# Candidate tables of the row picking moved from SBUF into the free half of the key scores' PSUM bank

## What was changed

`cand` moves from SBUF into columns 320 to 427 of PSUM bank 0, beside the 256 columns of key scores. The candidate numbers 0 to 53 (`iota`) get a second copy in columns 256 to 309 of that bank, written once in the setup, and the compare reads that copy. `pick`, the product's other input and every output of the three passes stay in SBUF. `sim_used` is raised by the product rather than by the first lists' index search, so the bank is held longer.

```diff
@@ -123,7 +123,6 @@
         half = sb("half", [P, 2, 2, TOPK])
         half_i = sb("half_i", [P, 2, TOPK], U32)
         rest = sb("rest", [P, 2, NKEY])
-        cand = sb("cand", [P, 2, NC])
         cand2 = sb("cand2", [P, NC])
         best = sb("best", [P, 2, NT, TOPK])
         nbest = sb("nbest", [P, 2, NT])
@@ -148,6 +147,8 @@
 
         bank = [ctx.enter_context(nc.psum_tensor(f"bank{i}", [P, 512], F32)) for i in range(8)]
         sim_ps = bank[0]
+        iota_ps = bank[0][:, 2 * NKEY:2 * NKEY + NC]
+        cand = bank[0][:, 3 * NKEY - 64:3 * NKEY - 64 + 2 * NC].rearrange("p (k c) -> p k c", k=2)
         hx_ps = msg_ps = up_ps = [bank[1], bank[2]]
         gate_ps = bank[1]
         kv_ps = bank[3]
@@ -722,8 +723,10 @@
             def query_keys():
                 dve.wait_ge(setup_mm, 2)
                 for q in range(4):
-                    last = V.tensor_copy(pk_w[:, q * 512:(q + 1) * 512], bank[PK_BANKS[q]][:, :])
-                last.then_inc(setup_cp, 1)
+                    c = mark(V.tensor_copy(pk_w[:, q * 512:(q + 1) * 512], bank[PK_BANKS[q]][:, :]))
+                after(c)
+                V.tensor_copy(iota_ps, iota[:, :]).then_inc(setup_cp, 1)
+                dve.wait_ge(setup_cp, 2)
 
             def statistics(f, n):
                 if n == 0:
@@ -886,11 +889,7 @@
                     after(c[p])
                     m[p] = mark(V.match_replace(rest[:, p, :], half[:, 0, p, 0:8], sim[p], LOWEST))
                 for p in range(2):
-                    ins = V.max_index(half_i[:, p, 0:8], half[:, 0, p, 0:8], sim[p])
-                    if p == 1:
-                        ins.then_inc(sim_used, 1)
-                    else:
-                        mark(ins)
+                    mark(V.max_index(half_i[:, p, 0:8], half[:, 0, p, 0:8], sim[p]))
                 for p in range(2):
                     after(m[p])
                     c[p] = mark(V.max(half[:, 0, p, 8:16], rest[:, p, :]))
@@ -926,12 +925,12 @@
                 dve.wait_ge(best_ready, n + 1)
 
                 shape = [P, TOPK, NC]
-                c = mark(V.tensor_tensor(pick[:, :, :], iota[:, :].unsqueeze(1).to_broadcast(shape),
+                c = mark(V.tensor_tensor(pick[:, :, :], iota_ps.unsqueeze(1).to_broadcast(shape),
                                          pos[:, :].unsqueeze(2).to_broadcast(shape), ALU.is_equal))
                 after(c)
-                c = mark(V.tensor_tensor(pick[:, :, :], pick[:, :, :],
-                                         cand[:, 1, :].unsqueeze(1).to_broadcast(shape), ALU.mult))
-                after(c)
+                V.tensor_tensor(pick[:, :, :], pick[:, :, :],
+                                cand[:, 1, :].unsqueeze(1).to_broadcast(shape), ALU.mult).then_inc(sim_used, 1)
+                dve.wait_ge(sim_used, n + 1)
                 c = mark(V.tensor_reduce(row_f[:, :], pick[:, :, :], AX.X, ALU.add))
                 after(c)
                 V.tensor_copy(row_i[:, par, t, :], row_f[:, :]).then_inc(row_ready, 1)
```

## The program it belongs to

```python
def _pk(x, Wq_pk, pk_keys):
    q = (x @ Wq_pk).reshape(b, n, P, HEADS, DIM_KEY).transpose(2, 0, 1, 3, 4)
    sim = jnp.einsum('pbnhd,pkhd->pbnhk', q, pk_keys)
    scores, idx = jax.lax.top_k(sim, PK_TOPK)            # 16 of 128, two sets
    index = idx[0][..., :, None] + idx[1][..., None, :] * NUM_KEYS
    score = scores[0][..., :, None] + scores[1][..., None, :]
    final_scores, pk_idx = jax.lax.top_k(score, FINAL_TOPK)       # 16 of the pairs
    final_indices = jnp.take_along_axis(index, pk_idx, axis=-1)   # the row picking
    return jax.nn.softmax(final_scores, axis=-1), final_indices
...
k = jnp.einsum('bnhk,bnhkd->bnhd', kv_scores, keys_table[ind])
v = jnp.einsum('bnhk,bnhkd->bnhd', kv_scores, values_table[ind])
```

## The kernel as it stood

| what | value |
|---|---|
| time, median of 3 runs (lowest to highest) | 10705.25 us (10703.8 to 10724.94) |
| span of the profiled execution | 10704.9 us |
| GpSimd (POOL) busy | 8057.5 us, 75% |
| TensorE (PE) busy | 7510.4 us, 70% |
| VectorE (DVE) busy | 5506.8 us, 51% |
| ScalarE (ACT) busy | 4098.3 us, 38% |
| chain that ended last | POOL 67%, issue 22%, PE 6%, DVE 2%, others 1% or less each |

### One profiled run, no edit

How to read it: one execution, slowest core, us unless ns; L and a number is a source line. 1 busy time by engine, 2 the same in 40 slices (tenths; PEclk the granted TensorE clock), 3 DMA queues, 4 the chain that set the end, 5 groups by cost and what they waited for, 6 DMA issues and landing times.

```text
span 10704.9 us, 113170 instructions
## 1 busy us (share of the span) xinstructions
PE 7510.4 (70%) x29040; PEld 5732.6 (54%) x29040; DVE 5506.8 (51%) x23698; ACT 4098.3 (38%) x12195; POOL 8057.5 (75%) x8202
## 2 busy tenths in 40 slices
PE   6776767677676776767767677676766767667666
PEld 4555555555555555555555455455555555555444
DVE  5555554555545555455554555545554555555543
ACT  3433433344343433433334334333433334334322
POOL 3777777777777777777777777777777777777777
PEclk7888888888888888888888888888888888888878
DMA  2333333333333333333333333333333333333333
GB/s 76 102 103 109 103 108 103 103 107 103 108 103 108 101 102 109 103 109 103 102 109 103 109 103 102 108 103 108 103 102 108 103 107 102 103 108 104 103 103 98
DMA packets 421129, 1111.26 MB, mean 104 GB/s; under 512 B 132627, under 2 KB 149523, under 8 KB 420116
## 3 DMA queue, kind: packets, MB, share of 16 engines
q0 software_dynamic: 393216, 1074.27, 35.2%
q1 hardware_dynamic: 27284, 29.64, 0.9%
HBM read 1099.19 MB, written 4.19 MB: 103 GB/s over the span
## 4 chain that ended last, share of the span: by engine, by line
POOL 67%; issue 22%; PE 6%; DVE 2%; ACT 1%; DMA 1%; POOLq 1%; SPq 0%; DVEq 0%; ACTq 0%
POOL rows L289 67%; PE bank L422 3%; DMA rows<-table,row_i 1%; PE bank L435 1%; PE bank L400 0%; ACT diag L619 0%; POOLq L286 0%; PE bank L368 0%; ACT L610 0%; PE bank L339 0%; ACT prob L632 0%; DVE yb L965 0%; PE bank L358 0%; PE bank L438 0%; DVE nrow L949 0%
## 5 line engine op out<-in xcount | busy, mean ns | idle before, releaser
L289 POOL DMA_INDIRECT rows<-table,row_i x8192 | 8056.2, 983 | 2629.3 <-issue 2613.2
L422 PE MATMUL bank<-rows,diag 128*128 128x256 f32 x16384 | 4647.1, 450 | 2067.9 <-DMA rows<-table,row_i 1965.3
L422 PEld LDWEIGHTS bank<-rows,diag 128*128 128x128 f32 x16384 | 3750.4, 232 | 2937.2 <-issue 2079.6
L619 ACT ACTIVATE diag<-ident,wgt 128x128 f32<-128x128 f32 x8192 | 2441.5, 389 | 3.4 <-DVE wgt L943 3.4
L625 ACT ACTIVATE kv<-bank 128x256 f32<-128x256 f32 x512 | 196.1, 383 | 4995.2 <-PE bank L422 4995.2
L883 DVE MAX8 half<-bank 128x8 f32<-128x128 f32 x1024 | 254.0, 289 | 2518.2 <-PE bank L410 2506.7
L435 PE MATMUL bank<-kT,qT 128*128 128x128 f32 (+3 forms) x1024 | 443.2, 520 | 170.7 <-DVE kT L961 170.7
L929 DVE TENSOR_TENSOR pick<-iota,pos 128x864 f32<-128x864 f32 x512 | 542.5, 1060 | 17.6
L932 DVE TENSOR_TENSOR pick<-pick,cand 128x864 f32<-128x864 f32 x512 | 542.2, 1059 | 17.8
L935 DVE TENSOR_REDUCE row_f<-pick 128x16 f32<-128x864 f32 x512 | 539.1, 1053 | 17.8
L632 ACT ACTIVATE prob<-bank,nrow 128x128 f32<-128x128 f32 (+3 forms) x512 | 270.1, 527 | 665.1 <-DVE nrow L949 665.1
(11 more groups left out here) (130 smaller groups left out, 7880.6 us busy)
## 6 DMA issues: line engine op xcount, KB each, us to landing
rows<-table,row_i POOLq DMA_INDIRECT x8192, 2.8
adj_sb<-adjT SPq DMA_DIRECT2D x16, 1024.0 KB
xb<-x_in SPq DMA_DIRECT2D x16, 256.0 KB, 2.9
out<-yb SPq DMA_DIRECT2D x15, 256.0 KB, 3.0
w_sb<-w SPq DMA_DIRECT2D x2, 1024.0 KB
rows<-wpkT SPq DMA_DIRECT2D x1, 512.0 KB
rows<-keysT SPq DMA_DIRECT2D x1, 512.0 KB
wq_sb<-wq SPq DMA_DIRECT2D x1, 512.0 KB
```

Of the source, the lines that this page charges most:

```text
L289: pool.indirect_dma_start(rows[:, GROUP * ring + k, :], None, table, bass.IndirectOffsetOnAxis(ap=row_i[:, par, t, GROUP * g + k:GROUP * g ...
L422: last = mm(kv_ps[:, 0:2 * D], diag[:, t % 2, k, :], rows[:, slot, :], start=(k == 0), stop=(k == TOPK - 1))
L619: last = A(diag[:, t % 2, k, :], ident[:, :], ACT.Copy, scale=wgt[:, par, t, k:k + 1])
```

## Measured

Change in run time: -2.6%.

The kernel after takes 10425.83 us (median of 4 runs, 10425.17 to 10427.86), against 10707.27 us of the kernel before over the runs made beside it: ratio 0.9737, 95% interval 0.9723 to 0.975. The span of the profiled execution is 10423.4 us, 281.5 us shorter than before.

What follows compares the result with a forecast made beforehand. The prediction took GpSimd's back-to-back gathers as the bound: 10705 us less 270 us of stalls behind compare and product gives 10435 us, range 10400 to 10490, with a floor of 10402 us if every stall went.

Steps and rivals of the forecast that it cites:

- The other stalls: Gathers stalled by passes that stay (masks' conversion, candidate sums): 33 us, expected to remain.
- GpSimd sets the end: GpSimd's 8192 gathers run back to back, mean 0.983 us busy with 0.30 us of issue between, and set the end.
- Two SBUF inputs, and not the output or the broadcast reads: Compare and product stall gathers through their second SBUF input; the stall vanishes with it, 270 us off GpSimd.
- strongest rival: Stall comes from the passes' SBUF output or broadcast reads and stays, TensorE sometimes late: about 10715 us; no separate chance given.
- Size of the stall behind the two passes: Gather stall at compare and product: 0.53 us on average in sixteen units read, 512 x 0.53 = 270 us.
- The longer hold costs nothing: Longer bank hold delays only TensorE's next key scores, while TensorE waits 1965 us for gathered rows; nothing reaches GpSimd.
- One pass freed alone: If only compare or product is freed, a gather escaping one mostly meets the other: estimated 10650 us.

## Review

### Why the prediction was right, and where a term was off

**The main cause.** The gain is the end of a stall: GpSimd's gathers (indirect DMAs of table rows) were held up behind two VectorE passes of the row picking, the compare and the product, that read both inputs from SBUF. In the kernel before, 446 of the 8192 gathers stood behind one of them, 232 + 30 = 262 us in all. With one input of each pass in PSUM none does, though the passes take the same time (1.06 and 1.05 us) and more gathers start inside them (927 against 526). The other stalls fell by 19 us at the same time, from 46.5 to 27.8. Together that is 281 us, and the span fell by 281.5 us.

**GpSimd sets the end: right.** The prediction said that 8192 gathers run back to back with 0.30 us of issue between them, so that whatever shortens them shortens the kernel. The gathers' busy time fell from 8056.2 to 7772.9 us, their idle time stayed (2629.3 and 2630.0 us), and the time followed.

**Two SBUF inputs, and not the output or the broadcast reads: right.** The prediction named as its strongest rival that the stall comes from the passes' SBUF output or their broadcast reads. The output stayed in SBUF, and the stall vanished. With the compare alone reading PSUM no gather stalled behind the compare and 468 did behind the product; with the product alone, none behind the product and 388 behind the compare. The stall goes by which pass has two SBUF inputs.

The broadcast reads are parted from the second input only in part by these runs: the compare still reads the positions from SBUF by broadcast, but the tables that moved to PSUM, the candidate numbers and the candidates, are themselves read by broadcast. Another pass in the kernel before shows that no broadcast read is needed: a sum of two 128x512 tiles in the front layers, both in SBUF and neither broadcast, stalled all 20 gathers that started inside it, as here (start us, duration us, instruction):

```profile
704.29 0.68 DVE L819 SCALAR_TENSOR_TENSOR xb<-ex,xn 128x512 f32<-128x512 f32 x1
704.37 1.43 POOL L289 DMA_INDIRECT rows<-table,row_i  x1 [0.30 <-issue]
```

An instruction of the same kind with one of its two tiles in PSUM (`xb<-bank,gate,xb`, 128x128, 0.34 us) stalled none of the 113 gathers that started inside it. When a gather starts matters too: adding the mask to the attention scores, 0.68 us with two SBUF tiles, stalled none of 94 gathers, but all of these started in its first 0.01 or its last 0.1 us.

Two SBUF inputs are not the only way to stall a gather: the conversion of the integer mask to floats reads one SBUF tile and stalled all 27 gathers that started inside it in the kernel before. The sum that follows the product also reads one SBUF tile and stalled none of 109 there. In the kernel after, 13 gathers that start in the last 0.07 us of that sum take about 1.5 us; each ends 0.12 us behind a mask's conversion that starts during it, and they are put to that conversion here.

The Trainium skill, in "SBUF — State Buffer", section "SBUF: two separate sides", states that VectorE and GpSimd share one pair of SBUF ports as an exclusive lock: a VectorE instruction in a 2-port performance mode, or one with two SBUF inputs against a GpSimd operation that reads SBUF, has the pair for the whole instruction if it starts first, and the other engine blocks fully; if the GpSimd operation starts first, it is the other way round. On the blocked gathers, which take their row numbers from SBUF, this case's traces agree, with 1.73 us for a gather behind the compare against 0.95 us, and with 1.70 us for one behind the mask's conversion (1.22 us for 2048 elements). On VectorE's side they differ, and the measurement decides: a gather takes 0.95 us, but one that started up to 0.044 us behind a pass of the kernel before was not held up and lengthened the pass by 0.08 us at most, and one that started 0.05 us ahead of a pass left it at 1.06 us.

**Size of the stall behind the two passes: right within about 3%.** The prediction took a mean of 0.53 us per unit from sixteen units, 270 us for 512; the whole trace has 262 us, 0.51 per unit.

**The other stalls: mis-sized.** The prediction left 303 - 270 = 33 us with passes that the change doesn't touch, the mask's conversion and the candidate sums, and expected all of it to remain. There were 46.5 us, and 27.8 remain. This fall of 19 us, less the 8 us by which the stall behind the two passes was put too high, is why the gain is 281 us and not the 270 forecast. The candidate sums have next to nothing of it: one gather, 0.03 us above the mark of 0.946. About half of the fall is at the mask's conversion, 28.5 us before and 19.3 after, with the gathers that start just ahead of it. Most of the rest is at three other front-layer passes: the copy of the stream (3.7 us before, none after), the sum of two tiles (9.4 and 6.0) and a minimum with zero (2.8 and 0.1). The conversion stalled gathers for 28.7 us with the bank held longer and both tables in SBUF, for 28.7 us with the product alone reading PSUM, and for 19.1 us with the compare alone reading PSUM. That gathers come into these passes at other phases, after a picking whose compare no longer shifts them, fits this; it was not tested by itself.

**The longer hold costs nothing: right.** The bank now holds the tables until the product has read them, so TensorE waits 86.8 us for the product before it writes key scores. But it waits 1752 us for gathered rows anyhow, and GpSimd waits 4.9 us for TensorE in all (14.9 us before). With the bank held longer and the tables left in SBUF, the kernel took 10703.45 us against 10705.46 (ratio 0.9998, 0.9988 to 1.0008).

**One pass freed alone: right in kind, rough in size.** The prediction said that, with one of the two passes freed, a gather which escapes it mostly meets the other, and estimated 10650 us. Measured were 10640 us with the compare freed and 10666 us with the product freed, so that each alone brings 65 and 40 us and both together 281. The reason is in the spacing: two passes of 1.06 us lie 0.03 us apart, gathers start every 0.946 + 0.30 = 1.25 us, and a gather that is held up by the compare starts its successor about when the sum starts. So in the kernel before 446 of the 512 pickings held up one gather and none held up two, nearly always at the compare, and the product, with 37 stalls, seemed almost harmless until the compare was freed.

### What to carry to other kernels

Where an engine that runs back to back has a mean duration above its median, look for the few long instructions and for what runs on the other engines while they are long: here 446 of 8192 gathers held 262 us. Here VectorE passes of 0.7 to 1.1 us with two SBUF inputs stalled GpSimd's indirect DMAs; with one input in PSUM that was free anyhow the pick passes took no longer, and VectorE as a whole was busy 26.6 us more, off the critical path. A single SBUF input is no guarantee, as the mask's conversion shows. Free all neighbouring passes at once, and don't price one of them by the stalls behind it in the trace before: the first takes the stalls that the next would have caused.

### What the hardware showed that I had not expected

The product's two SBUF inputs caused 30 us of stalls in the kernel before and 220 us once the compare ahead of it was freed, with the same instruction and the same duration.

The exchange goes both ways. In the kernel before, a gather that started 0.04 us into the product was not held up; the product took 1.13 us instead of 1.06. This is so of all 34 compares and products that took longer than 1.065 us: a gather started between 0.01 us ahead of the pass and 0.044 us into it, while the earliest gather that was held up started 0.049 us in. In the kernel after none of the 1024 passes is longer than 1.06 us. From the timeline of the kernel before:

```profile
4226.71 1.06 DVE L929 TENSOR_TENSOR pick<-iota,pos 128x864 f32<-128x864 f32 x1
4227.81 1.13 DVE L932 TENSOR_TENSOR pick<-pick,cand 128x864 f32<-128x864 f32 x1
4227.85 0.95 POOL L289 DMA_INDIRECT rows<-table,row_i  x1 [0.30 <-issue]
```
